# A fused graph-network kernel: four buffers of one-hots in the counting, and a later hand-over of the sums in the edge stage

### Which function is being tuned?

```python
# x: 1250 x 512; src, dst: 21250 edges, sorted by dst
def _L0(x, Ws_self, Ws_neigh, bs, src, dst):
    deg = segment_sum(ones, dst)
    inv_deg = 1 / clip(deg, 1)
    for l in range(3):
        neigh = segment_sum(h[src], dst) * inv_deg
        h = h @ Ws_self[l] + neigh @ Ws_neigh[l] + bs[l]      # relu but for the last
    return h
def _L1(x, idx_i, idx_j, f_ij, rcut_ij, r_ij, ...):
    xs, xv = x @ W_in2f_s, x @ W_in2f_v                       # table of rows, one per node
    h = shifted_softplus(f_ij @ Wf1 + bf1)
    W = (h @ Wf2 + bf2) * rcut_ij                             # one filter per edge
    m = concatenate([s2 * W, v2 * W, ...])                    # from xs[idx_j], xv[idx_j], r_ij
    agg = segment_sum(m, idx_i)
    ...                                                       # S and V from agg
x = layernorm(x + _L0(x, ..., src, dst))
x = layernorm(x + _L1(x, src, dst, edge_attr_20, edge_weight, edge_attr_3, ...))
```

### What was edited?

The one-hots get four buffers in place of two, laid over the space of both weight tiles, and the loops of this stage run over four groups at a time. VectorE waits for a new semaphore that TensorE raises after the counting matmuls of a group, and not for the end of the re-add. In the edge stage each `take_sums` and `add_sums` moves to a later place in the order of its engine: those of the first pair from the end of their own group into the next one, those of the second pair to a later place in the next one. `counts` and PSUM buffers keep their number.

```diff
+def over_fours(engine, groups, body):
+    assert groups % 4 == 0 and groups >= 12
+    for h in range(4):
+        body(h, h)
+    with engine.Fori(0, groups // 4 - 2, 1) as i:
+        for h in range(4):
+            body(4 * i + (4 + h), h)
+    for h in range(4):
+        body(groups - 4 + h, h)
...
-        oh_dst = at(R_WS, "oh_dst", [P, 2, GT, NP], BF16)
-        oh_own = at(R_WS + 4 * GT * NP, "oh_own", [P, 2, GT, P], BF16)
+        oh_dst = at(R_WS, "oh_dst", [P, 4, GT, NP], BF16)
+        oh_own = at(R_WS + 8 * GT * NP, "oh_own", [P, 4, GT, P], BF16)
...
# GpSimd
             def edge_group(g, h):
...
                 for k in range(KT):
-                    if k == 2 and not (isinstance(g, int) and g == 0):
-                        add_sums(g - 1, 1)
                     if left >= 1:
                         gather(1 - h, k)
-                    if k == 1 and left >= 2:
-                        pool.wait_ge(s["rec_hi"], 2 * (g + 2) + 1)
-                        split_features(g + 2)
-                    if k == 1 and left >= 1:
-                        split_hidden(g + 1, 1 - h)
-                add_sums(g, 0)
+                    if k == 1:
+                        if not (isinstance(g, int) and g == 0):
+                            add_sums(g - 1, 0)
+                        if left >= 2:
+                            pool.wait_ge(s["rec_hi"], 2 * (g + 2) + 1)
+                            split_features(g + 2)
+                        if left >= 1:
+                            split_hidden(g + 1, 1 - h)
+                if not (isinstance(g, int) and g == 0):
+                    add_sums(g - 1, 1)
...
             over_groups(pool, SG, edge_group)
+            add_sums(SG - 1, 0)
             add_sums(SG - 1, 1)
...
# ScalarE: store_counts runs under over_fours, with u = h % 2 for its PSUM banks
...
             def group(g, h):
...
                 direct(g, h, 0)
+                if not is_first:
+                    take_sums(g - 1, 0)
                 if left >= 2:
                     stage_features(g + 2)
                 begin_dot(g, h, 2)
                 direct(g, h, 1)
-                if not (isinstance(g, int) and g == 0):
-                    take_sums(g - 1, 1)
                 if left >= 1:
                     hid_hi(g + 1, 1 - h)
                 begin_dot(g, h, 3)
                 direct(g, h, 2)
+                if not is_first:
+                    take_sums(g - 1, 1)
...
-                take_sums(g, 0)
                 if left >= 2:
                     hid_1(g + 2)
...
# VectorE
             def one_hots(g, h):
-                atleast(dve, s["group_summed"], NS * (g - 1))
+                atleast(dve, s["group_counted"], g - 3)
...
# TensorE
             def count_group(g, h, counts, same):
...
+                u = h % 2
                 for k in range(GT):
                     pe.wait_ge(s["one_hots"], 2 * (g * GT + k + 1))
                     for a, z in COUNT_SLICES:
-                        mm(psf[:, 1536 * h + a:1536 * h + z], oh_own[:, h, k, :], oh_dst[:, h, k, a:z],
-                           start=(k == 0), stop=False)
+                        last = mm(psf[:, 1536 * u + a:1536 * u + z], oh_own[:, h, k, :], oh_dst[:, h, k, a:z],
+                                  start=(k == 0), stop=False)
+                last.then_inc(s["group_counted"], 1)
```

More of the change, by code:

```diff
@@ L204, in gnn_resnorm @@
         DEAD_BLOCKS = (head_end - R_AT) // (4 * NP)
-        oh_dst = at(R_WS, "oh_dst", [P, 2, GT, NP], BF16)
-        oh_own = at(R_WS + 4 * GT * NP, "oh_own", [P, 2, GT, P], BF16)
+        oh_dst = at(R_WS, "oh_dst", [P, 4, GT, NP], BF16)
+        oh_own = at(R_WS + 8 * GT * NP, "oh_own", [P, 4, GT, P], BF16)
+        assert 8 * GT * (NP + P) <= 16 * K * D
         COUNT_SLICES = [(a, min(a + 512, NP)) for a in range(0, NP, 512)]
@@ L277, in gnn_resnorm @@
             "rec_loaded",
-            "one_hots", "group_summed", "counts_stored", "deg_summed", "inv_ready",
+            "one_hots", "group_counted", "group_summed", "counts_stored", "deg_summed", "inv_ready",
             "many_ready", "h_turned", "ht_hi", "ht_done", "g_ready", "g_hi",
@@ L468, in add_sums @@
                 n = 2 * g + u
-                b = block_of(nc.gpsimd, two, n, u == 1)
+                b = block_of(nc.gpsimd, two, n, u == 0)
                 pool.wait_ge(s["sums_taken"], n + 1)
@@ L622, in store_counts @@
             def store_counts(g, h, counts):
-                b = block_of(nc.scalar, loaded, g, h == 0)
+                b = block_of(nc.scalar, loaded, g, h % 2 == 0)
+                u = h % 2
                 for i, (a, z) in enumerate(COUNT_SLICES):
@@ L626, in store_counts @@
                     act.sem_inc(s["act_turns"], 1)
-                    act.activation(counts[:, bass.ds(b * NP + a, z - a)], psf[:, 1536 * h + a:1536 * h + z], ACT.Copy
+                    act.activation(counts[:, bass.ds(b * NP + a, z - a)], psf[:, 1536 * u + a:1536 * u + z], ACT.Copy
                                    ).then_inc(s["counts_stored"], 1)
@@ L634, in _ @@
                     act.activation(AT[:, j * NP:(j + 1) * NP], iota_n[:, :], ACT.Copy, scale=0.0).then_inc(s["at_zeroed"], 1)
-                over_groups(act, G, lambda g, h: store_counts(g, h, AT))
+                over_fours(act, G, lambda g, h: store_counts(g, h, AT))
             with act.Else():
-                over_groups(act, G, lambda g, h: store_counts(g, h, AT_rounded))
+                over_fours(act, G, lambda g, h: store_counts(g, h, AT_rounded))
             for i in range(2):
@@ L737, in group @@
                 left = SG - 1 - g if isinstance(g, int) else SG
+                is_first = isinstance(g, int) and g == 0
                 if left >= 1:
@@ L771, in _ @@
             over_groups(act, SG, group)
+            take_sums(SG - 1, 0)
             take_sums(SG - 1, 1)
@@ L966, in one_hots @@
                                     ALU.is_equal).then_inc(s["one_hots"], 1)
-            over_groups(v, G, one_hots)
+            over_fours(v, G, one_hots)
             v.tensor_scalar(dst_idx[:, :], dst1[:, :], -1.0, 0.0, ALU.add, ALU.max).then_inc(s["slots_known"], 1)
@@ L1240, in count_group @@
             def count_group(g, h, counts, same):
-                b = block_of(nc.tensor, loaded, g, h == 0)
+                b = block_of(nc.tensor, loaded, g, h % 2 == 0)
+                u = h % 2
                 for k in range(GT):
@@ L1250, in count_group @@
                     pe.sem_inc(s["pe_turns"], 1)
-                    mm(psf[:, 1536 * h + a:1536 * h + z], same, counts[:, bass.ds(b * NP + a, z - a)],
+                    mm(psf[:, 1536 * u + a:1536 * u + z], same, counts[:, bass.ds(b * NP + a, z - a)],
                        start=False, stop=True).then_inc(s["group_summed"], 1)
@@ L1256, in _ @@
                 pe.wait_ge(s["at_zeroed"], 2 * NB)
-                over_groups(pe, G, lambda g, h: count_group(g, h, AT, ident[:, :]))
+                over_fours(pe, G, lambda g, h: count_group(g, h, AT, ident[:, :]))
             with nc.tensor.Else():
                 pe.wait_ge(s["at_zeroed"], NB)
-                over_groups(pe, G, lambda g, h: count_group(g, h, AT_rounded, ident_r[:, :]))
+                over_fours(pe, G, lambda g, h: count_group(g, h, AT_rounded, ident_r[:, :]))
             pe.wait_ge(s["counts_stored"], NS * G)
```

### What did one profiled run look like?

The page is one execution under the profiler, slowest core; times in us unless marked ns, Lnnn a source line. Parts: engine busy times, 40 slices in busy tenths (PEclk is TensorE's granted clock), DMA queues, the critical chain, the costliest instruction groups (busy, mean ns, idle before and its releaser), DMA issues.

```text
span 1288.8 us, 22124 instructions
## 1 busy us (share of the span) xinstructions
PE 1131.4 (88%) x4466; PEld 717.6 (56%) x4535; DVE 870.6 (68%) x2266; ACT 754.3 (59%) x1730; POOL 587.5 (46%) x605
## 2 busy tenths in 40 slices
PE   1889788778789999999977999999999999999955
PEld 0556444444448778778864555555555555555444
DVE  9999966665545422233468888888888888888615
ACT  4455455555551211130047888888889888888634
POOL 2677878871000000000016766666676667766400
PEclk9999899999999999999988999999999999999978
DMA  7221111110001110011054777777777777777722
GB/s 248 59 65 14 13 11 12 11 11 3 0 1 34 42 34 1 1 42 34 16 209 120 176 183 181 178 175 184 172 179 179 182 181 177 181 176 181 152 40 80
DMA packets 49786, 126.88 MB, mean 98 GB/s; under 512 B 10125, under 2 KB 16597, under 8 KB 49485
## 3 DMA queue, kind: packets, MB, share of 16 engines
q0 software_dynamic: 33408, 99.40, 33.9%
q1 hardware_dynamic: 16330, 26.85, 6.2%
HBM read 66.88 MB, written 10.92 MB: 60 GB/s over the span
## 4 chain that ended last, share of the span: by engine, by line
PE 45%; DMA 14%; DVE 13%; issue 13%; POOL 9%; POOLq 2%; ACT 1%; DVEq 1%; ACTq 0%
DMA agg<-sums_sb 14%; PE ps L1287 11%; PE ps L1178 8%; PE ps L1246 8%; PE ps L1251 6%; DVE spread L904 5%; POOL rows L460 4%; POOL hid L503 2%; PE ps L1362 2%; POOL gather_idx L455 2%; PE ps L1197 2%; DVE oh_dst L965 1%; PE ps L1376 1%; PE ps L1375 1%; PE ps L1169 1%
## 5 line engine op out<-in xcount | busy, mean ns | idle before, releaser
L460 POOL DMA_INDIRECT rows<-node_rows,gather_idx x184 | 188.9, 1026 | 81.1 <-issue 41.7
L1362 PE MATMUL ps<-WF,hid 128*128 128x512 f32 x552 | 193.4, 459 | 2.0 <-POOL hid L503 2.0
L1376 PE MATMUL ps<-msg,hot 128*128 128x512 f32 x368 | 187.9, 592 | 0.0
L1375 PE MATMUL ps<-msg,hot 128*128 128x512 f32 x368 | 187.7, 591 | 0.0
L627 ACT ACTIVATE AT_r<-ps 128x512 f32 (+1 forms) x276 | 125.3, 526 | 98.7 <-PE ps L1251 98.7
L725 ACT ACTIVATE msg<-msg,rec 128x128 f32<-128x128 f32 x552 | 178.8, 388 | 1.9 <-DVE msg L1089 1.8
L507 POOL MEMSET agg<- 128x5120 f32 x1 | 4.4, 4365 | 355.2 <-PE ps L1178 355.2
L1246 PE MATMUL ps<-oh_dst,oh_own 128*128 128x512 bf16 (+1 forms) x508 | 115.3, 347 | 47.5 <-DVE oh_dst L965 35.6
L1287 PE MATMUL ps<-GN,AT_r 128*128 128x512 f32 x600 | 143.2, 393 | 3.3 <-DVE GN L887 3.3
L473 POOL DMA_DIRECT2D agg<-sums_sb x92 | 90.1, 979 | 105.9 <-DMA agg<-sums_sb 89.2
L1362 PEld LDWEIGHTS ps<-WF,hid 128*128 128x128 f32 x552 | 105.6, 191 | 43.0 <-issue 30.2
(11 more groups left out here) (215 smaller groups left out, 2028.2 us busy)
## 6 DMA issues: line engine op xcount, KB each, us to landing
agg<-sums_sb POOLq DMA_DIRECT2D x92, 512.0 KB, 4.7
x_in<-in_x SPq DMA_DIRECT2D x18, 256.0 KB, 3.7
raw<-in_L_gnn_Ws_neigh SPq DMA_DIRECT2D x3, 1024.0 KB, 7.1
edge_slots<-pads SPq DMA_DIRECT2D x8, 368.0 KB, 10.0
rec<-edge_slots SPq DMA_DIRECT2D x1, 2944.0 KB, 9.7
rows<-node_rows,gather_idx POOLq DMA_INDIRECT x184, 4.2
node_rows<-TAB SPq DMA_DIRECT2D x10, 256.0 KB, 2.7
out<-X SPq DMA_DIRECT2D x9, 256.0 KB
```

Of the source, the lines that this page charges most:

```text
L460: pool.indirect_dma_start(out=rows[:, h, k, :], out_offset=None, in_=table[:, :], in_offset=bass.IndirectOffsetOnAxis(ap=gather_idx[:, h, ...
L1362: last = mm(ps[:, 2 + k % 2, :], hid[:, h, h_part, k * P:(k + 1) * P], WF[:, w_part, :, :], start=False, stop=(j == 2))
L1375: mm(ps[:, bank, :], own, msg[:, k, M_SA:M_SA + 4, :], start=first, stop=last_k)
L1376: mm(ps[:, bank + 1, :], own, msg[:, k, M_SA + 4:M_ALL, :], start=first, stop=last_k).then_inc(s["edges_summed"], 1)
```

### How long did it take before?

| what | value |
|---|---|
| median of 3 runs | 1289.55 us |
| the profiled execution: its own time / its span | 1290.93 / 1288.8 us |
| busy: PE / DVE / ACT / POOL | 88% / 68% / 59% / 46% |
| one-hot matmuls, L1246 | 508 recorded, 347 ns each |
| stores of counts, L627 | 276, 526 ns each |
| adding DMAs, L473 | 92 of 512 KB, 4.7 us to landing |

### What did the forecast say?

ScalarE's stores and TensorE were to limit the count stage together, TensorE the edge stage after GpSimd; 1289.5 less 44 (count stage) and 10 (edge stage) gave 1235 us, range 1220 to 1256.

### What happened to the run time?

The edit saved 1.7% of the run time.

The changed kernel takes 1267.79 us (median of 4 runs, 1266.41 to 1268.41) against 1289.80 us for the kernel before beside it (4 runs): ratio 0.9828, 95% interval 0.9812 to 0.9843, so 22 us faster. Forecast were 54 us, 1235 us. The measured time lies outside the range of 1220 to 1256.

A forecast was written before the change was run, and what follows sets the result against it.

The forecast's parts named there:

- the count stage: Count stage, first to last store of counts: 219 us today, 175 us at 1.9 us a group, 44 us less.
- the idle row: Count stage: TensorE's 0.94 us idle before counting again, taken as waiting for VectorE's one-hots, which the change frees earlier.
- The ring: Count stage: cycle through all four engines; without VectorE, re-add, store, next re-add, counting: 3.7 to 3.9 us for two groups.
- The edge stage: Edge stage: 0.25 us off each of 46 groups, 11 us, less 1 to 2 in the tail; 10 us in the sum.
- the new ring: Edge stage, GpSimd: copy and gathers inside one landing (5.38), splits and two gathers behind the other add (about 5.6), about 11.0.
- TensorE taking over at 11.4: Edge stage: GpSimd's cycle falls from 11.63 to about 11.0 us, so TensorE, nearly full, sets the group at about 11.4.
- The way to the other side: Edge stage: add ahead of splits delays hid, TensorE waits each group; 1.3 us times 46, 1305 us; chance of slower 0.03.
- The later tail: Edge stage: one add more in the tail gives back 1 to 2 us of the 11 us gain.

### Why was the prediction wrong?

In all, 54 us were forecast and 22 measured; the count stage, with 34 us too few, is the whole of the miss.

**The count stage, forecast 44 us, measured 10.** The failed step is the reading of the idle row. The prediction took TensorE's 0.94 us before the counting of every second group as a wait for VectorE's one-hots, because the profile names VectorE there, and let it vanish once the one-hots were freed earlier. It was TensorE's own queue. Between the last slice of a re-add and the next counting the queue turns the loop (a branch of 218 ns and its arithmetic) and loads the block numbers from memory (311 ns, with 157 ns of arithmetic behind it), with nothing to overlap but the end of the last slice. Four runs settle it. With only the release of the buffers moved ahead of the re-add, the time was that of before (ratio 1.0006, 0.9993 to 1.0019) and the gap stayed at 0.9 us. With only the loop changed to four groups a turn, two buffers and the old release, the stage ended as early as in the changed kernel (last store at 370.6 and 370.0, before at 380.3). And the changed kernel with one load for four groups in place of two took 1256.36 us, 11.4 less, its gap of 0.5 us gone; with each of those loads made twice it took 1300.11 us, 32 more, and the gaps grew by 0.65 us. So the four buffers and the earlier release, the part the forecast rested on, gave nothing that can be measured. The gain in this stage, 10 us, came from a side effect of having four buffers: the loop body was made twice as long, so that 44 turns of the loop became 21, 23 fewer at about 0.4 us. The ring was also said to run through all four engines; it has three, as GpSimd takes no part in it.

**The arithmetic of the ring was right without the queue.** The sum of 2.49 for re-add to re-add, 0.2 for the last slice and at most 1.25 for the counting gave 3.7 to 3.9 us for two groups; with the 0.9 that the prediction struck out it is 4.6 to 4.8, close to the 4.82 that the trace shows before. With a single load for four groups, the three steps from counting to counting without a turn or a load between them take 1.83, 1.69 and 2.11 us (302.57 to 304.40, and 307.39 over 309.08 to 311.19), 1.88 in the mean, where the forecast had 1.85 to 1.95 per group. The forecast price of 44 us is also close to all the idle time that TensorE's rows show ahead of the counting in this stage before the change: 40.1 us in 44 waits. No run takes both the turns and the loads away, so that the whole 44 us can be had that way is not shown.

The Trainium skill, "Perfetto Trace Analysis", section "Sequencer Loop", says that a sequencer reads an instruction, pushes it on if it is an engine's, and itself starts executing it if it is a control instruction. This trace agrees: the counting comes only after the queue's loads and branch, in order.

**The edge stage, forecast 10 us, held in sum, in part by luck.** The change's edge part alone took 1279.71 us beside 1289.59 (ratio 0.992, 0.9894 to 0.9946), 10 us. That GpSimd and the adding DMAs paced the stage, 6.25 and 5.38 us from add to add, was read rightly. The size of the new ring was not: forecast 5.38 for the part with copy and gathers inside one landing and 5.6 for the other, 11.0, with TensorE taking over at 11.4; measured 5.95 and 5.41, 11.36. The first part is longer because its add lands after 5.2 us and not after 4.6; why it does, no run shows. TensorE is busy for 447.0 of the 450 us between 715 and 1165 us, 11.28 of the 11.36 us of a group. So both limits lie within 0.1 us of each other, and no run here separates them.

Two more sizes of this stage were off and nearly cancelled. The forecast took 0.25 us off each of 46 groups, 11 us, and gave 1 to 2 back at the tail. With the edge part alone the period fell by 0.33 us in the median (11.65 to 11.32) and the adding DMAs took 15.4 us less from first to last, but the first came 2.8 us later. That ScalarE's order mattered was not in the forecast: with GpSimd's order alone, only 5 us came (3 to 7). GpSimd then waited 6.9 us (between 715 and 1165 us) for ScalarE's high part of hid, so ScalarE's old order probably held it back, though no run moves that order alone.

**The way to the other side**, hid held back by the add ahead of the splits, did not come about: TensorE's wait for it fell from 11.3 to 1.9 us between 715 and 1165 us. The later tail cost 0.8 us (TensorE's wait for the last landing 12.7 before, 13.5 after), forecast 1 to 2.

**The range** of 1220 to 1256 us failed with the one step: it left no room for the case that VectorE was never what TensorE waited for.

### What carries over to other kernels?

When a loop of short matmul groups shows a gap that repeats once per turn, look at the engine's own queue for branches, register loads and address arithmetic in the gap before believing the engine named beside it. Test the named releaser against its own row: if it ended well before, or itself waits for this engine, it is not the cause. Packing several indices into one word (11.4 us here) or taking more groups to a turn (8 us here) takes such work off the path without touching a buffer.

### What did the runs show of the hardware?

- A load of a register from on-chip memory on TensorE's queue has a record of 0.31 us, with 0.16 us of arithmetic behind it, but a second one in the same place made the gap 0.65 us longer. The Trainium skill, "DMA: Bandwidth & Descriptors", section "Latency and other measured facts", gives a `tensor_load` a floor of about 600 ns; the longer gap agrees with it, the record by itself is half of it.
- The branch of the loop takes 218 ns on TensorE's queue, 45 on ScalarE's and 56 on VectorE's in the same turn. Between 140 and 330 us ScalarE and VectorE wait for TensorE for 77.9 and 64.7 us, so their branches probably set no time; no run tests it.
- While GpSimd splits features and hid, a small operation of VectorE can stand still for the whole of it: a one-hot of 128x128 took 2.05 us at 804.11 after the change, against a median of 0.28, while GpSimd's two splits ran from 803.91 to 806.06. Before, the one-hots were spared (the longest took 0.54) and another line was hit: the product x_in at 807.94 took 1.30 us beside GpSimd's split of hid, and its longest 2.15, against a median of 0.34.

```profile
804.11 2.05 DVE L1123 TENSOR_SCALAR hot<-iota_n,own 128x128 f32<-128x128 int16 x1
```

The row of the kernel before:

```profile
807.94 1.30 DVE L1094 SCALAR_TENSOR_TENSOR x_in<-rows,rec,x_in 128x128 f32<-128x128 f32 x1 [0.45 <-ACT x_in L716]
```

The Trainium skill, "GPSIMD Engine Reference", section "Specifications", has GpSimd's memory interfaces shared with VectorE and names contention with VectorE's instructions that have two SBUF inputs, among others; the product x_in is one of these and the overlap of its row with GpSimd's agrees, though no run separates that cause from another. GpSimd's split of hid took 1528 ns in the median after, 1313 before. VectorE's one-hots of this line went from 53.6 to 118.8 us in all and the products x_in from 106.4 to 71.0, and the stage became shorter all the same.
